# Key and query maxima as 32-row float32 products, low parts on GpSimd, and another order of the first loads

### What is the reference?

```python
def softmax_kernel(data, proj, is_query):          # 12 heads of 16, 64 features
    data_normalizer = data.shape[-1] ** (-0.25)
    ratio = proj.shape[0] ** (-0.5)
    data_dash = jnp.einsum('bhsd,md->bhsm', data_normalizer * data, proj)
    diag = 0.5 * data_normalizer ** 2 * jnp.sum(data * data, axis=-1, keepdims=True)
    if is_query:
        stab = jnp.max(data_dash, axis=-1, keepdims=True)
    else:
        stab = jnp.max(data_dash, axis=(-2, -1), keepdims=True)
    return ratio * (jnp.exp(data_dash - diag - stab) + EPS)
...
h = _L0_tok_ref(x, L0_tok_W, L0_tok_b)             # patches @ W + b
h = jnp.concatenate([h, txt], axis=1)
h = h + _L0_attn_ref(_layernorm(h), Wq, Wk, Wv, Wo, proj)
h = h + _L0_ffn_ref(_layernorm(h), in_weight, in_bias, out_weight)   # 192 -> 768 -> gelu -> 192
```

### What was edited?

Four things are changed together. (1) The maxima are float32 products of the unsplit values: per key tile 3 chunks x 4 quads of 32 rows, each quad on its own rows of TensorE and in its own bank, with a `proj` of two heads' columns; one tile's twelve products fill four banks, and two reductions of 12 heads x 64 empty them. (2) ScalarE copies queries and keys unsplit (`qk`); GpSimd makes the high and the low parts for the stack from that, for a whole group at once, and ScalarE's square reads the copy. (3) `rest` is issued on SyncE's queue right behind the first images, ahead of the second images, where it was on ScalarE's queue, and six filler matmuls stand ahead of each of the later embeddings. (4) The parts of the weights are split in another order: V's parts alone first, the output's later; GpSimd's and TensorE's order is moved to suit, two large memsets go from GpSimd to VectorE, and the feature projection is made from 128 columns where it had 512.

```diff
             for k in range(PARTS):
                 sp.dma_start(front[:, k], front_x[:, k]).then_inc(front_in[k], 16)
+            sp.dma_start(rest[:], rest_x).then_inc(rest_in, 16)
             sp.dma_start(second[:], x_second).then_inc(x1_in, 16)
...
-                sp.wait_ge(qk_hi_ready[g], CHUNKS)
+                sp.wait_ge(qk_split[g], 1)
                 place(qk_hi, 0, keys, stacked_k)
                 place(qk_hi, 2, keys, stacked_k)
-                sp.wait_ge(qk_lo_ready[g], CHUNKS)
+                sp.wait_ge(qk_split[g], 2)
...
+            def split_qk(g):
+
+                whole, hi = qk[g][:], qk_hi[g]
+                pool.wait_ge(qk_ready[g], CHUNKS)
+                chained(qk_split[g], nc.gpsimd.tensor_copy(hi, whole))
+                nc.gpsimd.tensor_tensor(qk_lo[g], whole, hi.bitcast(F32), ALU.subtract).then_inc(qk_split[g], 1)
+
+            clear(0)
+            pool.wait_ge(proj_scaled, 1)
...
             root(0)
             root(1)
             root(2)
-            root(3)
             split_w(0, W_PARTS[1])
             split_w(1, W_PARTS[1])
-            clear(0)
+            root(3)
             clear(1)
...
+            split_qk(0)
             split_w(0, W_PARTS[2])
             split_w(1, W_PARTS[2])
+            split_qk(1)
...
-            act.dma_start(rest[:], rest_x).then_inc(rest_in, 16)
...
-            def qk_parts(g, c):
-                bank = banks[:, QK_BANKS[g][c], 0:GT]
+            def copy_qk(g, c):
                 act.wait_ge(qk_mm[g], c + 1)
-                nc.scalar.activation(qk_hi[g][:, c], bank, ACT.Copy).then_inc(qk_hi_ready[g], 1)
-                nc.scalar.activation(qk_sq[g][:, c], bank, ACT.Square).then_inc(qk_sq_ready[g], 1)
+                nc.scalar.activation(qk[g][:, c], banks[:, QK_BANKS[g][c], 0:GT], ACT.Copy).then_inc(qk_ready[g], 1)
+
+            def square_qk(g):
+                act.wait_ge(qk_ready[g], CHUNKS)
+                nc.scalar.activation(qk_sq[g][:], qk[g][:], ACT.Square).then_inc(qk_sq_ready[g], 1)
...
-            def maxima(g, n):
-
-                c, t = divmod(n, len(KEY_TILES))
-                rows, heads = KEY_ROWS[t], slice(SIDE_HEADS * c, SIDE_HEADS * (c + 1))
-                dve.wait_ge(dash_mm[g], n + 1)
-                nc.vector.tensor_reduce(
-                    bounds[g][0:rows, t].rearrange("p (s h) -> p s h", s=2)[:, :, heads],
-                    banks[0:rows, dash_bank(g, n)].rearrange("p (s h m) -> p s h m", s=2, m=FEAT),
-                    AX_X, ALU.max).then_inc(maxed[g], 1)
+            def maxima(g, t):
+
+                rows = KEY_ROWS[t]
+                dve.wait_ge(dash_mm[g], t + 1)
+                for s in range(2):
+                    nc.vector.tensor_reduce(
+                        bounds[g][0:rows, t, s * QUAD:s * QUAD + HEADS].rearrange("p (a h) -> p a h", a=2),
+                        banks[0:rows, 2 * s:2 * s + 2, 0:3 * P].rearrange("p a (h m) -> p a h m", m=FEAT),
+                        AX_X, ALU.max).then_inc(maxed[g], 1)
...
                 slot = EMBEDDED[t]
                 if t > 0:
+                    warm_up(BETWEEN_PARTS // 2)
                     pe.wait_ge(rest_in if t == 1 else x1_in, 16)
...
-            def dash(g, n):
-
-                c, t = divmod(n, len(KEY_TILES))
+            def dash(g, t):
+
                 if t == 0:
-                    pe.wait_ge(qk_lo_ready[g], c + 1)
-                if n >= DASH_BANKS:
-                    pe.wait_ge(maxed[g], n - DASH_BANKS + 1)
+                    pe.wait_ge(qk_ready[g], CHUNKS)
+                if t > 0:
+                    pe.wait_ge(maxed[g], 2 * t)
                 elif g == 1:
-                    pe.wait_ge(maxed[0], UNITS - DASH_BANKS + n + 1)
-                out = banks[0:KEY_ROWS[t], dash_bank(g, n)]
-                hi, lo = qk_hi[g][:, c, KEY_TILES[t]], qk_lo[g][:, c, KEY_TILES[t]]
-                nc.tensor.matmul(out, hi, proj_hi[:], start=True, stop=False)
-                nc.tensor.matmul(out, hi, proj_lo[:], start=False, stop=False)
-                nc.tensor.matmul(out, lo, proj_hi[:], start=False, stop=True).then_inc(dash_mm[g], 1)
+                    pe.wait_ge(maxed[0], 2 * len(KEY_TILES))
+                for c in range(CHUNKS):
+                    for j in range(CHUNK_PAIRS):
+                        rows = slice(j * QUAD, (j + 1) * QUAD)
+                        last = nc.tensor.matmul(banks[0:KEY_ROWS[t], j, c * P:(c + 1) * P],
+                                                qk[g][rows, c, KEY_TILES[t]], proj[rows], start=True, stop=True)
+                last.then_inc(dash_mm[g], 1)
...
             for t in range(len(KEY_TILES)):
                 values(1, t)
-            dash(1, 0)
             pe.wait_ge(v_ready[1], 2)
             for c in range(CHUNKS):
                 diag_of(0, c)
-            pe.wait_ge(qk_lo_ready[1], CHUNKS)
+            dash(1, 0)
             transpose_bounds(0)
-            for n in range(1, 5):
-                dash(1, n)
```

More of the change, by code:

```diff
@@ L78 @@
 VW = DH + 1
-SIDE_HEADS = P // DH // 2
-UNITS = CHUNKS * 3
-DASH_BANKS = 4
 def split_passes(hi0, lo0, hi1, lo1, x_hi0, x_lo0, x_st1):
@@ L121, in build_program @@
         pow_tile, ln_eps = sb("pow_tile", [P, SLOTS]), sb("ln_eps", [P, SLOTS])
-        proj_in_rows, proj_mask = sb("proj_in_rows", [P, FEAT]), sb("proj_mask", [P, P // DH])
-        proj_raw = sb("proj_raw", [P, CHUNK_PAIRS * P])
-        proj_hi, proj_lo = sb("proj_hi", [P, CHUNK_PAIRS * P], F32R), sb("proj_lo", [P, CHUNK_PAIRS * P], F32R)
+        proj = sb("proj", [P, P])
+        proj_in_rows, head_sum, proj_mask = sb("proj_in_rows", [P, FEAT]), sb("head_sum", [P, 2]), sb("proj_mask", [P, 2])
         sel_raw = sb("sel_raw", [QUAD, HEADS * FEAT])
@@ L151, in build_program @@
         warm = qk_lo_all[:].rearrange("p g c t -> p (g c t)")[:, 0:2 * P]
+        qk = [sb(f"qk{g}", [P, CHUNKS, GT]) for g in range(GROUPS)]
         qk_sq = [sb(f"qk_sq{g}", [P, CHUNKS, GT]) for g in range(GROUPS)]
@@ L192, in build_program @@
         w0_in, w1_in, up_raw_in, w2_raw_in, b1_in = sem("w0_in"), sem("w1_in"), sem("up_raw_in"), sem("w2_raw_in"), sem("b1_in")
-        proj_in, proj_masked, proj_split = sem("proj_in"), sem("proj_masked"), sem("proj_split")
+        proj_in, proj_masked, proj_scaled = sem("proj_in"), sem("proj_masked"), sem("proj_scaled")
         const_pool, const_chain = sem("const_pool"), sem("const_chain")
@@ L203, in build_program @@
         xt_lo = [sems("xt_lo_a"), sems("xt_lo_f")]
-        qk_mm, qk_hi_ready, qk_sq_ready, qk_lo_ready = (sems(n) for n in ("qk_mm", "qk_hi_r", "qk_sq_r", "qk_lo_r"))
-        warm_ready, sel_made, sel_ready = sem("warm_ready"), sem("sel_made"), sem("sel_ready")
+        qk_mm, qk_ready, qk_sq_ready, qk_split = (sems(n) for n in ("qk_mm", "qk_ready", "qk_sq_r", "qk_split"))
+        warm_ready, sel_made, sel_cleared, sel_ready = (sem(n) for n in ("warm_ready", "sel_made", "sel_cleared", "sel_ready"))
         diag_w_ready = sem("diag_w_ready")
@@ L252, in pair_at @@
         def pair_at(pair):
[L254 to L259, removed]
+            return pair // CHUNKS, pair % CHUNKS
         def passes(c0, c1, x):
@@ L297, in _ @@
             sp.dma_start(up1_raw[REST:P], w1_t[P:DIM, :]).then_inc(up_raw_in, 16)
-            sp.wait_ge(sel_made, 3)
+            sp.wait_ge(sel_made, 1)
+            sp.wait_ge(sel_cleared, 2)
             for n in range(2):
@@ L360, in _ @@
                                     pattern=[[-1, HEADS * FEAT]], channel_multiplier=FEAT).then_inc(sel_made, 1)
-            for sel in (sel_q, sel_k):
-                nc.gpsimd.memset(sel[:].bitcast(F32), 0.0).then_inc(sel_made, 1)
             chained(const_chain, nc.gpsimd.memset(diag_w[:], 0.0))
@@ L374, in _ @@
                 for s in range(2):
-                    first = s * QUAD + SIDE_HEADS * c
-                    nc.gpsimd.tensor_copy(diag_w[:, c, first:first + SIDE_HEADS],
-                                          diag_b[:, SIDE_HEADS * s:SIDE_HEADS * (s + 1)]).then_inc(diag_w_ready, 1)
+                    heads = diag_w[:, c, s * QUAD:s * QUAD + HEADS].rearrange("p (a h) -> p a h", a=2)
+                    nc.gpsimd.tensor_copy(heads[:, :, 2 * c:2 * c + 2],
+                                          diag_b[:, 4 * s:4 * s + 4].rearrange("p (a h) -> p a h", a=2)
+                                          ).then_inc(diag_w_ready, 1)
             def split_w(n, part):
                 rows, value, hi, lo, done = ((P, w0_raw, w0_hi, w0_lo, w0_ready), (REST, w1_raw, w1_hi, w1_lo, w1_ready))[n]
-                pool.wait_ge(w_hi, 3 + n)
+                pool.wait_ge(w_hi, 2 * W_PARTS.index(part) + n + 1)
+                pool.wait_ge(done, W_PARTS.index(part))
                 nc.gpsimd.tensor_tensor(lo[0:rows, part], value[0:rows, part], hi[0:rows, part].bitcast(F32),
@@ L401, in split_ffn_lo @@
                                         ALU.subtract).then_inc(ffn_weights, 1)
+            def split_qk(g):
```

(113 more changed lines are left out.)

### Where does the old version spend its time?

How to read it: one execution, slowest core, us unless ns; L and a number is a source line. 1 busy time by engine, 2 the same in 40 slices (tenths; PEclk the granted TensorE clock), 3 DMA queues, 4 the chain that set the end, 5 groups by cost and what they waited for, 6 DMA issues and landing times.

```text
span 98.0 us, 1700 instructions; the slowest of 8 cores (94.1 to 98.0 us)
## 1 busy us (share of the span) xinstructions
PE 89.2 (91%) x639; PEld 75.4 (77%) x639; DVE 52.0 (53%) x129; ACT 36.8 (38%) x95; POOL 25.1 (26%) x68
## 2 busy tenths in 40 slices
PE   4999369995999999999999999999899999999990
PEld 4999146974868775555899999998899998976550
DVE  4396050696259852899958545466384445200030
ACT  0500003067235629313354881617737132533000
POOL 6997111308950007870030002004000040000000
PEclk9999966999999999999999999999999999999999
DMA  1999999920676077700000000000000000200002
GB/s 19 233 231 268 277 241 227 213 99 0 159 173 164 20 171 171 169 5 7 0 0 0 3 7 0 0 0 0 7 0 0 0 0 0 87 0 0 0 0 95
DMA packets 3736, 7.46 MB, mean 76 GB/s; under 512 B 992, under 2 KB 1680, under 8 KB 3728
## 3 DMA queue, kind: packets, MB, share of 16 engines
q1 hardware_dynamic: 3168, 6.87, 28.8%
q10 hardware_dynamic: 560, 0.48, 1.8%
HBM read 4.02 MB, written 0.43 MB: 45 GB/s over the span
## 4 chain that ended last, share of the span: by engine, by line
PE 68%; DMA 11%; DVE 8%; ACT 5%; issue 2%; POOL 1%; ACTq 1%; DVEq 0%
PE banks L1018 12%; DMA rest<-rest_x 11%; PE banks L1003 8%; PE banks L932 7%; PE banks L946 6%; PE banks L810 6%; PE banks L875 3%; PE banks L877 3%; PE banks L876 3%; PE banks L859 3%; PE banks L967 3%; PE banks L825 3%; DVE nb L650 2%; PE banks L904 2%; ACT v L452 2%; PE banks L846 2%
## 5 line engine op out<-in xcount | busy, mean ns | idle before, releaser
L631 DVE TENSOR_REDUCE bounds<-banks 91x8 f32<-91x512 f32 (+1 forms) x18 | 11.6, 681 | 3.8 <-PE banks L877 3.7
L685 DVE TENSOR_TENSOR h<-banks,h 128x384 f32<-128x384 f32 (+2 forms) x7 | 3.0, 440 | 13.2 <-PE banks L1018 10.8
L932 PE MATMUL banks<-v,kp 91*128 91x68 f32 (+1 forms) x72 | 9.4, 266 | 0.0
L932 PEld LDWEIGHTS banks<-v,kp 91*128 91x128 f32 (+1 forms) x72 | 9.2, 192 | 0.1
L329 POOL TENSOR_TENSOR var_eps<-bn_mv,ln_eps 128x1 f32<-128x1 f32 (+2 forms) x6 | 1.4, 234 | 29.5 <-DVE bn_mv L582 29.5
L1003 PE MATMUL banks<-qk_hi,up_hi 128*128 128x256 f32 (+1 forms) x36 | 8.9, 320 | 0.0
L798 PE MATMUL banks<-qk_lo 128*128 128x256 f32 x40 | 7.5, 352 | 1.3 <-DVE qk_lo L707 1.3
L1018 PE MATMUL banks<-w_sb,front 128*128 128x192 f32 (+1 forms) x36 | 8.0, 350 | 0.0
L798 PEld LDWEIGHTS banks<-qk_lo 128*128 128x128 f32 x40 | 6.8, 252 | 1.3 <-DVE qk_lo L707 1.3
L468 ACT ACTIVATE qp<-banks 128x272 f32<-128x272 f32 x12 | 4.6, 397 | 8.1 <-PE banks L918 8.1
L875 PE MATMUL banks<-proj_hi,qk_hi 128*91 128x512 f32 (+1 forms) x18 | 7.3, 404 | 0.1
(11 more groups left out here) (115 smaller groups left out, 190.7 us busy)
## 6 DMA issues: line engine op xcount, KB each, us to landing
stack<-qk_hi SPq DMA_DIRECT2D x16, 102.0 KB, 2.2
front<-front_x SPq DMA_DIRECT2D x3, 320.0 KB, 6.3
stack<-qk_lo SPq DMA_DIRECT2D x8, 102.0 KB, 2.2
w_sb<-w SPq DMA_DIRECT2D x1, 576.0 KB, 10.0
second<-x_second SPq DMA_DIRECT2D x1, 384.0 KB, 11.2
raw<-w_all SPq DMA_DIRECT2D x1, 384.0 KB, 12.0
raw<-w_all SPq DMA_DIRECT2D x2, 192.0 KB, 11.2
raw<-w_t SPq DMA_DIRECT2D x1, 384.0 KB, 8.9
```

What stands on the lines that cost most here:

```text
L631: nc.vector.tensor_reduce(bounds[g][0:rows, t].rearrange("p (s h) -> p s h", s=2)[:, :, heads], banks[0:rows, dash_bank(g, n)].rearrange(" ...
L932: last = nc.tensor.matmul(banks[:, FOUR[g][2 + n], o:o + images * 2 * VW], kp[g][0:rows, t, p * P:(p + 1) * P], v_aug[g][t][0:rows, :, 2 * ...
```

### What were the times without the change?

| | before |
|---|---|
| time, median of 3 runs | 99.49 us (98.82 to 100.67) |
| the profiled execution's own time | 99.74 us |
| its span, slowest core | 98.0 us (cores 94.1 to 98.0) |
| TensorE matmul busy | 89.2 us (91%) |
| VectorE busy | 52.0 us (53%) |
| ScalarE busy | 36.8 us (38%) |
| GpSimd busy | 25.1 us (26%) |
| mean granted clock of the cores | 0.983 (cores 1, 2, 6) to 1.000 |

### Did it help?

Slower: a run takes 19.3% more time than it did.

The changed kernel takes 118.49 us (median of 4 runs, 117.9 to 123.08), against 99.91 us for the kernel before beside it (4 runs, 98.82 to 100.67): a ratio of 1.193, 95% interval 1.179 to 1.207 (the two medians alone give 1.186). The run of 123.08 us was in a slower state, with clocks down to 0.688 where the others have 0.764 or more, and the ratio leaves such runs out. The profiled execution took 118.76 us with a span of 117.0 us. The forecast was 91.5 us.

The account below looks back on a forecast made before the run. The prediction took the kernel to be bound by TensorE (91% of the span). Front 3 us and maxima 5.5 us gained, a cast 0.5 us lost: 99.5 - 3 - 5.5 + 0.5 = 91.5 us, range 88.5 to 96.5.

Parts of the forecast that it names:

- the half clock: Front, left patches' product: ran at half clock, 3.83 us where the next twelve take 2.22; expected mostly to go.
- the stretched cast: A cast like that of 2.43 us, beside GpSimd's work, may be met again: 0.5 us lost.
- in the shade: Low parts moved from VectorE to GpSimd: about 2.2 us for 816 columns and a copy before them, during the maxima.
- The four row groups: Maxima's float32 products on TensorE: 0.7 us a key tile if the groups run side by side, 2.9 us one after another.
- Its strongest way to a slower kernel: Row groups one after another, 17.4 us of products for 12.4, and no gain at the front: 102 us; slower 0.07.
- The gain of the maxima stage: Products 8 us less on TensorE, but alternating with VectorE's reductions, so only about 5.5 us arrive at the stage's end.
- The front: First half: left patches' wait and half clock mostly go, about 2 us; values' 1.16 us wait goes too; 3 us together.

### Why was the prediction wrong?

The main cause of the slowdown from 99.9 to 118.5 us is TensorE's clock: it falls to 1.2 GHz at a new wait of 3.44 us for the key bound, and stays there for some 55 us (39.5 to 94 us on the slowest core) on seven of eight cores. With 20 filler matmuls put into that wait, and nothing else altered, the kernel takes 94.75 us, 5% less than before, and no core shows a mean clock under 0.993.

- **The clock.** The forecast took the half clock as something that the change would only remove, at the front, and gave the middle part none: it booked the maxima's matmuls as pure cost and put at nothing what they did besides. That was the step that failed. In the kernel before, 12 matmuls of 512 columns, four units of the maxima, filled TensorE's wait for the bound; the change took them away. With four units of them cut to one matmul of 128 columns each in the kernel before, and nothing of the change in it, the idle grew to 2.48 us on five cores and the clock fell on four of these. The Trainium skill, in "TensorE: Matmul & The Clock Gate", section "What's actually happening", says that throttled is the default state and that activity releases it. The traces agree in part: the clock is 0.50 behind a wait of 3.44 us and 1.00 behind the same stretch filled, but activity alone did not release it on seven cores, as the next point shows.
- **Why it stayed low.** TensorE was busy without a break behind the wait (10.00 of 10.00 us in each of the windows from 50 to 90 us), about half of the time at the low clock in float32 products of 34 and 68 columns (28.3 us on the page of core 0, where core 5, at full clock for nearly all of them, has 15.9 us). This work keeps a full clock, as the kernel before and the kernel with the filled wait show, but on seven cores it didn't win it back; it returned only in the feed-forward part. With the 20 fillers of 384 columns put behind the wait instead, it was back 1 to 4 us after they began, and the kernel took 102.06 us. On core 5 the clock returned near 45 us without them and the core ended at 94.6 us; why there and not on the others, the runs don't show. The price agrees: from the bound's product to the end core 0 takes 117.0 - 39.9 = 77.1 us, and the slowest core with the filled wait 93.1 - 39.8 = 53.3 us, 23.8 us less.
- **Where the wait came from.** The bound was late in the kernel before as well: three of its steps on VectorE took 0.78, 2.42 and 0.43 us there on the slowest core, 3.6 in sum, beside the feed-forward weights' splits and two memsets on GpSimd; in the changed kernel they took 0.89, 0.97 and 1.12 us, 3.0 in sum, beside the same splits. So the stretched cast, for which the forecast allowed 0.5 us, was no new loss. The low parts moved to GpSimd, which it put "in the shade", did not run beside these steps (they ended at 36.4 us, before the first of the three); whether they pushed the weights' splits into them was not tried by itself. New was that the filling work was gone: cutting it alone gave the kernel before an idle of 2.48 us. With the bound computed ahead of the second group's first reductions the changed kernel's wait was 2.49 us too, so that order is worth about the other 1 us; a second wait of 0.90 to 1.27 us followed, and it took 118.16 us. GpSimd's work is still a large part of the length: with it held back until the bound was ready, the three steps took 0.43, 0.29 and 0.43 us and the wait was 1.62 us. Then a later VectorE step took 2.81 us instead of 0.55, a wait of 2.06 us opened there, the clock fell all the same, and the time was 115.21 us. The Trainium skill ("SBUF — State Buffer", section "SBUF: two separate sides") says that VectorE and GpSimd share a port pair that is locked, not divided, for a whole instruction; the trace agrees in that the slowed steps are those that read only SBUF, while the step of `bound` that reads a bank beside the same work kept its 0.43 us.
- **The four row groups.** That they run side by side was right: 24 passes take 0.91 us where 24 x 0.12 = 2.9 us was the estimate for one after another. The forecast had 0.7 us. Its strongest way to a slower kernel, in which they would not, did not happen (and its 102 us was too low by its own terms: 17.4 us of products for 12.4, and no gain at the front, already make 104.5); the slowdown came by a way that was not named.
- **The gain of the maxima stage** was forecast at 5.5 us; with the clock kept it is 1.7 us. From the first product for the values to the first context product the slowest core took 24.96 us before and 23.28 us with the filled wait. Six tiles hold TensorE for about 0.84 us each, 5.0 us instead of 12.4, 7.4 us less, and idle or filled waits of 1.23, 0.88 and 3.4 us, where the kernel before had two of 0.19, give 5.1 us of it back; 0.6 us is not accounted for. With one set of four banks, each set of products waits for the reductions, and the bound waits behind them. The term was mis-sized by 3.8 us.
- **The front** was right in size. The latest core reached the values' first product at 24.39 us before and at 21.09 us in the changed kernel, 3.3 us for the 3 us forecast: no half clock there, and the wait of 1.16 us for the low weights is gone. Three cores had the half clock before; the five without it got there at 20.80 to 22.61 us, all eight of the changed kernel at 19.50 to 21.09, so about 1.3 to 1.5 us came without the clock, and most of the rest is the half clock (the left patches' product took up to 3.83 us at it instead of 2.15). The left patches themselves came no earlier on some cores (11.95 us on core 0, against 11.72 us before).

Put together, with the clock kept: about 3.6 us at the front (24.39 to 20.74 us) and 1.7 us in the maxima, 5.3 us, against 5.1 us measured (99.86 - 94.75).

### What carries over to other kernels?

Before work is taken off TensorE, look at which wait it was filling. If it opens, price the clock as well as the idle: here 3.44 us of idle cost about 24 us, and 20 filler matmuls removed that. Note in the profile what follows the wait, too: with 512-column products behind it a fallen clock was back in some 3 us, with this attention's products only after some 55 us on seven cores. And see which SBUF-only steps of VectorE on the critical chain GpSimd's work runs beside.

### What did the runs show of the hardware?

- The attention's products held a clock of 1.00 and did not win it back from 0.50 in over 50 us of unbroken work, on seven of eight cores; runs of 384- or 512-column matmuls won it back in 1 to 4 us. Which property of these matmuls counts, their columns or their type, was not tried.
- Ahead of the bound's product an idle of 1.05 us cost no core its clock (three cores), 2.48 us cost it on four of five, 3.44 us on every core of two runs; 1.62 us, in the kernel with GpSimd held back, was followed by the fall on three of eight. At the front of the kernel before, 2.03, 2.37 and 2.57 us cost it on three cores and 2.68 us on a fourth did not, so the length of the idle doesn't settle it. Two waits of 2.49 and about 1.2 us with one short product between them cost it on all eight.
- A cast of 64 x 272 values on VectorE took 0.29 us with GpSimd at rest and 0.97 us beside the split of the feed-forward weights. Where two memsets on GpSimd followed the split, it took 0.98 us on three cores, with 1.64 us for the memsets, and 2.41 us on five, with 1.48 or 1.49 us.
- Twelve float32 products of 32 rows over four row groups and four banks, 24 passes of 128 columns, took 0.91 us at full clock and 1.60 us at half, a ratio of 1.8.
